# First head's products among the mixture's last transposes, and a split shared output projection

## The chip, the cores and the metric

The kernel runs on one core of a Trainium2 chip. The metric is the time of one execution in device microseconds (us). TensorE multiplies matrices, VectorE and ScalarE work elementwise, GpSimd does some elementwise work and the indirect (gather) transfers, SyncE (SP) issues most other DMAs. Each engine runs its own queue in order and meets the others at semaphores.

## The reference

A graph network of two layers on 1250 nodes with 512 features and 20000 edges:

```
x = x + gnn0(layernorm(x))          # sum over neighbours, linear, batch norm
x = x + moe0(layernorm(x))          # 16 experts, 4 per row: the "mixture"
x = x + gnn1(layernorm(x))          # attention over edges, 8 heads of 64, then W_ff
x = x + moe1(layernorm(x))          # shared SwiGLU (1024) + 8 experts, 2 per row
```

In the last line, with `f` the normalised rows, the shared part is `out = (silu(f A) * (f B)) @ shared_out_w.T + shared_out_b`, and the routed part adds `comb[:, e] * (h_expert @ expert_out_weight[e].T)` for the two chosen experts of a row and `cnt @ expert_out_bias`, where `cnt` counts the choices. Attention needs, for head g, the products of the normalised rows with the head's query and key weights and, for every two heads, with 128 columns of the value weights.

## The kernel before

Rows are handled as ten tiles of 125 (NT), features as four chunks of 128 (DC). Columns of 1250 are cut into three spans of 500, 500 and 250 (SPANS). Each stage is a block of five written-out instruction streams; at its end all engines meet (the barrier, L822 for the mixture). The order of the work is written by hand.

**Drain of the mixture** (`mixture_stage`, L752). After the last expert, VectorE adds the gathered expert rows to X (L999). For the last of four additions per tile it normalises the tile in `NextNorm.vector` (L384 to L391: statistics, reciprocal, XN), with ScalarE's square root between (L401). TensorE transposes the tile in four pieces (`NextNorm.tensor`, L418) into one of four PSUM banks, and ScalarE copies it to XT (L404), in its queue behind the square root of the tile two further on.

**Start of attention** (`attention_stage`, L1126). SP loads the biases BQK, BV, BFF (L1198 to L1200). GpSimd clears half of KLOW (L1229), scales BQK (L1232) and the query half of the first WQK (L1245), then adds BFF to X tile by tile (L1248). TensorE does `project_v(0)`, 40 products of 128 columns (L1457), then `project_qk(0)`, three spans of four products (L1470). VectorE adds the value bias (L1265). For each span ScalarE writes Q and twice KHIGH, rounded (L1374, L1376), and VectorE writes the remainders (L1272, L1274). The first unit's scores (L1484) wait for all of these. WQK and WV are loaded ahead, at the mixture's start (`load_projections`, L1119).

**Shared layer at the end** (`feedforward_stage`, L1541). Chunk j of eight covers 128 of the 1024 hidden columns. For each chunk and span (a unit m = 3j + i) TensorE makes gate and value with 24 products: rounded weights times rounded rows, times the rows' remainders, and the weights' remainders times rounded rows (L2067). Two PSUM banks hold a unit. ScalarE takes the SILU (L1959), VectorE multiplies (L1862) into HIDFIRST (chunks 0, 1) or HIDLATE (2 to 7), unrounded. Chunks 0 and 1 run ahead of the routed experts' loop (L2095), chunks 2 to 7 behind it. Chunk weights come by SP two chunks ahead (L1627); ScalarE rounds them (WINHIGH, L1926), VectorE forms the remainder (WINLOW, L1846). Beside this GpSimd gathers the routed rows (L1718) and VectorE adds them to X (L1893), from chunk 3 on. Then TensorE transposes the counts (L2108), ScalarE copies them to CT (L1994), and for each row tile TensorE does eight full-precision products with WSHARED (2 MB, one load, L1659) and one of CT with the biases (L2117); VectorE adds the result to X (L1907), and SP stores the tile (L1665).

Of the kernel before, what the change touches and what calls it, by code (L numbers as in the profile page):

```python
# [15 lines left out]
N = 1250  # L16
D = 512
# [13 lines left out]
HEADS, DK = 8, 64  # L31
H2 = 1024
# [719 lines left out]
def mixture_stage(nc, k, d):  # L752
# [14 lines left out]
    with ctx:  # L767
# [32 lines left out]
        bank = [pb(f"mbank{i}", [128, 512], F32) for i in range(8)]  # L800
        ybank, tbank, hbank = bank[0:4], bank[4:6], bank[6:8]
        nextnorm = NextNorm(sem, "a", bank[0:4])
# [19 lines left out]
        with nc.Block() as block:  # L822
# [34 lines left out]
            def _(pool):  # L857
# [3 lines left out]
                D1.gpsimd(nc, pool)  # L861

# [201 lines left out]
            def _(pe):  # L1064
# [51 lines left out]
                nextnorm.tensor(nc, k, pe)  # L1116


def load_projections(sp, k, d):  # L1119

    for g in range(2):
        sp.dma_start(k.WQK[g][:, :, :], d["qk_w"][g].rearrange("(c p) f -> p c f", p=128)).then_inc(k.wqk_in[g], 16)
# [3 lines left out]
def attention_stage(nc, k, d):  # L1126
# [6 lines left out]
    SCALE = 1.0 / float(np.sqrt(DK))  # L1133
# [11 lines left out]
    with ctx:  # L1145
        BQK = sb("BQK", [128, HEADS], F32)
        BV = sb("BV", [TP, D], F32)
        BFF = sb("BFF", [TP, D], F32)
# [15 lines left out]
        score = pb("score", [128, 1536], F32)  # L1164
        turn = pb("turn", [128, 1536], F32)
        message = pb("message", [128, 512], F32)
        ff = pb("ff", [128, D], F32)
        bias_in, zeroed_scaled = sem("bias_in"), sem("zeroed_scaled")
        bff_added = sem("bff_added")
        wff_in, wff_high, wff_low = sem("wff_in"), sem("wff_high"), sem("wff_low")  # L1170
        v_mm, v_biased, v_high, v_low = sem("v_mm"), sem("v_biased"), sem("v_high"), sem("v_low")
        proj_mm, qk_high, qk_low = sem("proj_mm"), sem("qk_high"), sem("qk_low")
# [7 lines left out]
        turn_tile = lambda t: turn[0:TP, 512 * (t // 4) + TP * (t % 4):512 * (t // 4) + TP * (t % 4 + 1)]  # L1180

# [9 lines left out]
        with nc.Block() as block:  # L1191
            @block.sync
            def _(sp):
# [3 lines left out]

                sp.dma_start(BQK[:, :], d["qk_b"]).then_inc(bias_in, 16)  # L1198
                sp.dma_start(BV[:, :], d["v_b"].rearrange("(a n) -> a n", a=1).to_broadcast([TP, D])).then_inc(bias_in, 16)
                sp.dma_start(BFF[:, :], d["ff_b"].rearrange("(a n) -> a n", a=1).to_broadcast([TP, D])).then_inc(bias_in, 16)  # L1200
# [27 lines left out]
            def _(pool):  # L1228
                pool.memset(KLOW[DOWN, :].bitcast(F32), 0.0).then_inc(zeroed_scaled, 1)  # L1229
                pool.wait_ge(bias_in, 48)  # L1230
                pool.wait_ge(zeroed_scaled, 1)
                pool.tensor_scalar(BQK[UP, :], BQK[UP, :], -SCALE, None, ALU.mult).then_inc(zeroed_scaled, 1)  # L1232

# [6 lines left out]
                for g in range(HEADS):  # L1240
                    pool.wait_ge(k.wqk_in[g % 2], 16 * (g // 2 + 1))
                    pool.wait_ge(zeroed_scaled, g + 2)
                    if g == 1:
                        pool.wait_ge(bff_added, NT)
# [986 lines left out]
```

## Time and profile before

| what | value |
|---|---|
| three runs, median (lowest to highest) | 1619.76 us (1614.93 to 1622.31) |
| profiled execution, its own time | 1618.82 us |
| its span in the trace | 1617.0 us |
| TensorE matmul busy | 1445.3 us (89%) |
| VectorE busy | 734.7 us (45%) |
| ScalarE busy | 644.2 us (40%) |
| GpSimd busy | 352.6 us (22%) |

The busy share of the span is an average over stages with different limits. The page also cuts the span into 40 slices of 40.4 us with tenths of busy time, and shows for TensorE the clock that was granted, in tenths of full speed. A wait shown in brackets is the engine's idle time ahead of the instruction and what ended it.

### The profile page before, as it was taken

The numbers are of one execution on the slowest core, as the hardware profiler recorded it, in microseconds if no ns is written. First come the engines' busy times: TensorE is split into PE (matmuls) and PEld (weight loads), VectorE is DVE, ScalarE is ACT, GpSimd is POOL, SyncE is SP. The second block draws the span as 40 slices with busy tenths as digits, with TensorE's granted clock in tenths as the row PEclk, the third lists the DMA queues.
The fourth block names the chain that finished last, engine by engine and source line by source line (L and its number), as shares of the span: only waits on it lengthen the run. The fifth ranks groups of instructions, "written<-read, shape, count | busy, mean of one in ns | idle before, by whom it ended". The sixth has DMA issues, their size and how long they took to land. (4 is left out here: it accounts for less than half of the span.)

```text
span 1617.0 us, 23033 instructions
## 1 busy us (share of the span) xinstructions
PE 1445.3 (89%) x7478; PEld 1086.9 (67%) x7479; DVE 734.7 (45%) x1438; ACT 644.2 (40%) x1118; POOL 352.6 (22%) x339
## 2 busy tenths in 40 slices
PE   5996999869999827999999999986999999989998
PEld 3565455637666615887887887875878788778733
DVE  6998330591000354674675674678521222123300
ACT  0134223435555423775675775763311222221100
POOL 0000000024222663011111121100031454753100
PEclk9998999959999967999999999997999999999999
DMA  3000992126666751243343343352043556653111
GB/s 95 0 1 0 392 409 108 64 97 200 213 206 208 222 156 40 26 61 62 41 62 61 50 58 46 54 135 69 11 129 99 189 176 226 197 178 103 54 32 32
DMA packets 114378, 184.44 MB, mean 114 GB/s; under 512 B 23264, under 2 KB 45792, under 8 KB 114305
## 3 DMA queue, kind: packets, MB, share of 16 engines
q0 software_dynamic: 39952, 72.72, 20.6%
q1 hardware_dynamic: 74333, 110.73, 19.8%
q8 instruction: 47, 0.77, 0.2%
q14 instruction: 26, 0.21, 0.0%
q10 hardware_dynamic: 20, 0.00, 0.0%
HBM read 95.01 MB, written 70.41 MB: 102 GB/s over the span
## 5 line engine op out<-in xcount | busy, mean ns | idle before, releaser
L1238 POOL DMA_DIRECT2D X<-OUTS x70 | 59.3, 848 | 364.9 <-ACT OUTS L1389 299.8
L1302 DVE TENSOR_TENSOR PTL<-turn,PTH 125x1000 fp32r<-125x1000 f32 (+1 forms) x160 | 121.9, 803 | 34.6 <-ACT PTH L1402 34.0
L1281 DVE CUSTOM_DVE_ANT_0 PROB<-score,NM 125x1250 f32<-125x1250 f32 x80 | 116.4, 1455 | 16.0 <-PE score L1484 15.9
L1402 ACT ACTIVATE PTH<-turn 125x1000 fp32r<-125x1000 f32 (+1 forms) x160 | 102.0, 691 | 52.4 <-PE turn L1519 52.1
L276 PE MATMUL pA<-hot_src,hot_dst 125*125 125x500 bf16 (+1 forms) x576 | 113.1, 351 | 10.5 <-DVE hot_src L232 10.5
L999 DVE SCALAR_TENSOR_TENSOR X<-RES,m_WEIGHT,X 125x512 f32<-125x512 f32 x40 | 29.9, 751 | 200.4 <-DMA RES<-m_rows_out,m_INDEX 200.4
L1107 PEld LDWEIGHTS mbank<-SLOTST,W 128*128 128x128 f32 x752 | 91.7, 195 | 42.5 <-issue 41.4
L1519 PE MATMUL turn<-IDENT,PROB 125*125 125x125 f32 x800 | 106.4, 282 | 9.5 <-DVE PTL L1302 8.9
L1381 ACT ACTIVATE PROB<-PROB,TOP 125x1250 f32<-125x1250 f32 x80 | 107.2, 1340 | 14.5 <-DVE TOP L1281 13.9
L1519 PEld LDWEIGHTS turn<-IDENT,PROB 125*125 125x125 f32 x800 | 98.9, 195 | 17.9 <-issue 17.4
L1484 PE MATMUL score<-KHIGH,Q 128*125 128x500 f32 (+1 forms) x240 | 89.6, 373 | 22.8 <-DVE TOP L1281 18.3
L1107 PE MATMUL mbank<-SLOTST,W 128*128 128x128 f32 x752 | 94.9, 281 | 14.9 <-issue 11.1
L232 DVE TENSOR_SCALAR hot_src<-nodes,src_e 125x1250 bf16<-125x1250 f16 x192 | 103.8, 541 | 0.0
L276 PEld LDWEIGHTS pA<-hot_src,hot_dst 125*125 125x125 bf16 x576 | 71.2, 139 | 47.8 <-DVE hot_src L232 23.1
L1508 PE MATMUL message<-PTH,VS 125*128 125x250 f32 x400 | 99.2, 284 | 0.0
L1508 PE MATMUL message<-PTL,VS 125*128 125x250 f32 x400 | 97.5, 281 | 0.0
L562 PE MATMUL gbank<-AT,XN 125*128 125x500 f32 (+1 forms) x240 | 86.4, 523 | 9.3 <-PEq L124 9.3
L1114 PE MATMUL mbank<-W,HID 128*128 128x512 f32 x188 | 89.5, 599 | 2.3 <-ACT HID L1043 2.2
L1876 DVE TENSOR_TENSOR SLOW<-fbank,SHIGH 128x512 fp32r<-128x512 f32 x48 | 33.1, 692 | 125.1 <-ACT SHIGH L1969 125.1
L1484 PE MATMUL score<-KLOW,Q 128*125 128x500 f32 (+1 forms) x240 | 83.5, 363 | 0.0
L562 PEld LDWEIGHTS gbank<-AT,XN 125*128 125x128 f32 x240 | 46.2, 193 | 49.3 <-issue 47.6
L1508 PEld LDWEIGHTS message<-PTH,VS 125*128 125x128 f32 x400 | 76.6, 192 | 3.0
(377 smaller groups left out, 2880.8 us busy)
## 6 DMA issues: line engine op xcount, KB each, us to landing
X<-OUTS POOLq DMA_DIRECT2D x70, 250.0 KB, 4.0
W<-w SPq DMA_DIRECT2D x32, 512.0 KB, 4.5
WRAW<-out_w POOLq DMA_DIRECT2D x16, 1024.0 KB, 7.1
f_rows_in<-BLANK SPq DMA_DIRECT2D x2, 7424.0 KB, 51.1
m_rows_out<-BLANK SPq DMA_DIRECT2D x1, 14080.0 KB, 38.5
SLOTS<-f_rows_in SPq DMA_DIRECT2D x50, 256.0 KB, 2.7
m_rows_out<-OUT SPq DMA_DIRECT2D x47, 256.0 KB, 3.4
f_rows_out<-BLANK SPq DMA_DIRECT2D x1, 6912.0 KB, 44.4
```

What stands on the lines that cost most here:

```text
L232: nc.vector.tensor_scalar(hot_src[:, s * N:(s + 1) * N], nodes[:, :], src_e[:, bass.ds(t + s, 1)], None, ALU.is_equal).then_inc(hot_ready, 1)
L276: last = nc.tensor.matmul(blocks5(out), hot_dst[:, s * TP:(s + 1) * TP], five(hot_src[:, s * N + c0:s * N + c0 + w]), start=opening and s ...
L562: last = nc.tensor.matmul(bank[g % 6][:, 0:w], k.XN[:, s, c * 128:(c + 1) * 128], k.AT[:, s, c0:c0 + w], start=s == 0, stop=s == NT - 1)
L1107: last = nc.tensor.matmul(hbank[h][:, 0:HALF_ROWS], W1[p][:, c, h * 128:(h + 1) * 128], SLOTST[:, c, :], start=c == 0, stop=c == DC - 1)
L1114: last = nc.tensor.matmul(ybank[0][:, :], HID[:, h, :], W2[p][:, h, :], start=h == 0, stop=h == HC - 1)
L1281: nc.vector.tensor_tensor_reduce(out=five(PROB[u % 3][:, :]), in0=blocks5(score[0:TP, 0:1280]), in1=five(k.NM[:, u % NT, :]), scale=1.0, s ...
L1302: nc.vector.tensor_tensor(pt_tiles(PTL, u, t0, n), turn_tiles(t0, n), pt_tiles(k.PTH, u, t0, n), ALU.subtract).then_inc(prob_low, 1)
L1381: nc.scalar.activation(PROB[u % 3][:, :], PROB[u % 3][:, :], ACT.Exp, bias=TOP[:, u:u + 1], scale=-1.0, accum_out=DEN[:, u:u + 1]).then_in ...
L1402: nc.scalar.activation(pt_tiles(k.PTH, u, t0, n), turn_tiles(t0, n), ACT.Copy).then_inc(prob_high, 1)
L1484: last = nc.tensor.matmul(blocks5(score[0:TP, col:col + w * 256 // 250]), Q[:, t * TP:(t + 1) * TP], five(K[:, c0:c0 + w]), start=part == ...
L1508: last = nc.tensor.matmul(message[:, 0:2 * TP], VS[:, q, h, :], P[p % 2][:, q, :], start=q == 0 and part == 0, stop=q == NT - 1 and part == 1)
L1519: last = nc.tensor.transpose(turn_tile(t), PROB[u % 3][:, t * TP:(t + 1) * TP], k.IDENT[0:TP, 0:TP])
```

## The change

First, `project_v(0)` and `project_qk(0)` leave the attention stage. A function `project_first(t)` is called behind each of NextNorm's transposes, one tile back, with the value products of tile t and, behind tiles 3, 7 and 9, the query/key products of a span. They go to the PSUM banks `score` (values) and the last part of `turn`, `message`, `ff` (query/key), which are now shared by both stages; the transposes have two banks instead of four. The evictions stay in the attention stage. The bias loads move into `load_projections`, and GpSimd's scaling of BQK and WQK[0] to the mixture's start.

Second, the shared output projection is done in two halves of four chunks, each with three rounded-part products in place of one full-precision product. The first half, with the counts' bias, stands between chunks 3 and 4, the second behind chunk 7. ScalarE writes HIDHIGH and VectorE HIDLOW for every unit (HIDFIRST is split in a block), and both split the weight halves. Part 0 is added to X before chunk 4. The additions of routed rows move from chunks 3 to 7 to chunks 4 to 7, five in each. From chunk 4 on the units rotate through three pairs of banks (`place`).

```
+                def project_first(t):
+
+                    pe.wait_ge(nextnorm.taken, t + 1)
+                    if t == 0:
+                        pe.wait_ge(k.wv_in, 16)
+                        pe.wait_ge(k.scaled, 2)
+                    i = t // 4
+                    for c in range(DC):
+                        last = nc.tensor.matmul(bank[i][0:TP, 128 * (t % 4):128 * (t % 4 + 1)], k.XT[:, c, t * TP:(t + 1) * TP], k.WV[:, c, :],
+                                                start=c == 0, stop=c == DC - 1)
+                    if t in (3, 7, 9):
+                        last.then_inc(k.v_mm, 1)
+                        c0, w = SPANS[i]
+                        for c in range(DC):
+                            last = nc.tensor.matmul(bank[5 + i][:, 0:w], k.WQK[0][:, c, :], k.XT[:, c, c0:c0 + w], start=c == 0, stop=c == DC - 1)
+                        last.then_inc(k.proj_mm, 1)
+
+                nextnorm.tensor(nc, k, pe, project_first)
...
+        def place(m):
+            return (ER + m) % 3 if m < 6 else 1 + m % 2 if m < 3 * HP else m % 3
...
+                sp.dma_start(WSHARED[:, :, :], woutv[0][:, 0:HP, :]).then_inc(shared_in, 16)
                 for j in range(4, HC):
                     sp.wait_ge(in_mm, 6 * (j - 1))
                     load_win(j)
+                    if j == HP:
+                        sp.wait_ge(shared_low, 1)
+                        sp.dma_start(WSHARED[:, :, :], woutv[0][:, HP:HC, :]).then_inc(shared_in, 16)
...
+                def late_rows(j):
+
+                    for i, (c0, w) in enumerate(SPANS):
+                        m = 3 * j + i
+                        dve.wait_ge(silu_done, m + 1)
+                        dve.wait_ge(in_mm, 2 * m + 2)
+                        nc.vector.tensor_tensor(SILU[m % 2][:, 0:w], SILU[m % 2][:, 0:w], bank[2 * place(m) + 1][:, 0:w], ALU.mult).then_inc(hid_done, 1)
+                        dve.wait_ge(late_high, m - 5)
+                        nc.vector.tensor_tensor(HIDLOW[:, j % HP, c0:c0 + w], SILU[m % 2][:, 0:w], HIDHIGH[:, j % HP, c0:c0 + w],
+                                                ALU.subtract).then_inc(late_low, 1)
...
                 chunk_low(2)
+                for j in range(2):
+                    split_first(j)
                 for j in range(2, HC):
                     if j + 1 < HC:
                         chunk_low(j + 1)
-                    shared_rows(j)
...
+                    late_rows(j)
+                    if j in (2, HP):
+                        split_weights(j // HP)
+                    if j == HP - 1:
+                        add_shared(0)
+                        dve.wait_ge(shared_added, NT)
+                    if j >= HP:
+                        for n in range(NT * TOP2 * (j - HP) // HP, NT * TOP2 * (j - HP + 1) // HP):
                             add_back(n)
                 dve.wait_ge(back_added, NT * TOP2)
...
+                add_shared(1)
...
+                def late_rows(j):
+
+                    for i, (c0, w) in enumerate(SPANS):
+                        m = 3 * j + i
+                        act.wait_ge(in_mm, 2 * m + 1)
+                        if m < 8:
+                            act.wait_ge(hid_done, m - 1)
+                        else:
+                            act.wait_ge(late_low, m - 7)
+                        nc.scalar.activation(SILU[m % 2][:, 0:w], bank[2 * place(m)][:, 0:w], ACT.Silu).then_inc(silu_done, 1)
+                        act.wait_ge(hid_done, m + 1)
+                        nc.scalar.activation(HIDHIGH[:, j % HP, c0:c0 + w], SILU[m % 2][:, 0:w], ACT.Copy).then_inc(late_high, 1)
...
+                        elif m < 3 * HP:
+                            pe.wait_ge(hid_done, m - 2 if j < 2 else m - 1)
                         else:
-                            pe.wait_ge(hid_done, m - 2 if j < 2 else m - 1)
+                            pe.wait_ge(cnt_copied, 3)
+                            pe.wait_ge(shared_added, NT)
+                            if m >= 3 * HP + 3:
+                                pe.wait_ge(hid_done, m - 2)
...
+                def shared_out(part):
+
+                    pe.wait_ge(shared_low, part + 1)
+                    for t in range(NT):
+                        pe.wait_ge(late_low, 3 * HP * (part + 1) - 6 - 2 + t * TP // 500 if t * TP < 1000 else 3 * HP * (part + 1) - 6)
+                        if t < 4:
+                            pe.wait_ge(hid_done, 3 * HP * (part + 1) - 1 + t // 2)
+                        if NT * part + t >= 4:
+                            pe.wait_ge(shared_added, NT * part + t - 3)
+                        for j in range(HP):
+                            for n, (rows, weights) in enumerate(((HIDHIGH, SHAREDHIGH), (HIDHIGH, SHAREDLOW), (HIDLOW, SHAREDHIGH))):
+                                last = nc.tensor.matmul(bank[2 + t % 4][0:TP, :], rows[:, j, t * TP:(t + 1) * TP], weights[:, j, :],
+                                                        start=j == 0 and n == 0, stop=part == 1 and j == HP - 1 and n == 2)
+                        if part == 0:
+                            if t == 0:
+                                pe.wait_ge(cnt_copied, 3)
+                            last = nc.tensor.matmul(bank[2 + t % 4][0:TP, :], CT[:, t * TP:(t + 1) * TP], EB[:, :], start=False, stop=True)
+                        last.then_inc(shared_mm, 1)
```

## Rows read from the trace of the kernel before

**Rows 1.** The page's 40 slices of the span, TensorE's granted clock in tenths.
```profile
PEclk9998999959999967999999999997999999999999
```

**Rows 2.** The chain that ended last, in order of time: start us, us, what.
```profile
1289.64 2.76 PE fy L2095 x12
...
1444.00 85.20 PE fbank L2067 x432
...
1529.85 1.01 PE fbank L2108 x8
...
1538.99 7.06 PE fbank L2114 x16
...
1610.94 1.06 PE fbank L2117 x2
1612.03 0.69 DVE X L1907
```

**Rows 3.** Timeline of TensorE, drain to second scores: start, us, operation, idle before.
```profile
611.01 1.09 PE L418 MATMUL mbank<-IDENT,XN 125*128 125x125 f32 x4 [1.14 <-DVE XN L391]
613.25 1.93 PE L418 MATMUL mbank<-IDENT,XN 125*128 125x125 f32 x8 [1.14 <-DVE XN L391]
616.12 10.95 PE L1457 MATMUL score<-WV,XT 128*125 128x128 f32 x80 [0.94 <-PEq L822]
626.90 8.56 PE L1470 MATMUL score<-XT,WQK 128*128 128x500 f32 x24
638.58 0.47 PE L1484 MATMUL score<-KHIGH,Q 128*125 128x500 f32 x1 [3.12 <-DVE KLOW L1274]
...
641.51 0.78 PE L1484 MATMUL score<-KHIGH,Q 128*125 128x500 f32 x1 [1.56 <-DVE TOP L1281]
...
645.59 0.78 PE L1484 MATMUL score<-KHIGH,Q 128*125 128x500 f32 x1 [1.64 <-DVE TOP L1281]
```

**Rows 4.** Windows: length, busy of PE, PEld, DVE, ACT, POOL, clock, DMA share, GB/s.
```profile
302.00:304.00 2.00, 2.00 (x16) 2.00 (x16) 1.20 (x4) 1.57 (x5) 0.00 (x0) 0.82 0.33 120
618.00:620.00 2.00, 2.00 (x11) 2.00 (x11) 0.00 (x0) 0.00 (x0) 0.00 (x0) 0.50 0.28 71
620.00:622.00 2.00, 2.00 (x20) 2.00 (x19) 0.00 (x0) 0.00 (x0) 0.00 (x0) 0.96 0.64 194
640.00:642.00 2.00, 0.49 (x1) 0.50 (x2) 1.45 (x2) 0.51 (x1) 0.00 (x0) 0.66 0.00 0
```

**Rows 5.** Timelines of ScalarE and VectorE, eviction of the first head's queries and keys.
```profile
630.55 0.67 ACT L1374 ACTIVATE Q<-score,BQK 64x500 fp32r<-64x500 f32 x1 [14.74 <-PE score L1470]
...
637.95 0.48 DVE L1274 SCALAR_TENSOR_TENSOR KLOW<-score,BQK,KHIGH 64x250 fp32r<-64x250 f32 x1
```

**Rows 6.** Timeline of GpSimd, start of the mixture and start of attention.
```profile
354.54 1.16 POOL L870 DMA_INDIRECT SLOTS<-m_rows,WHO  x1 [27.73 <-DVE TAIL L971]
...
623.59 0.26 POOL L1232 TENSOR_SCALAR BQK<-BQK 64x8 f32<-64x8 f32 x1 [6.04 <-DMA BFF<-ff_b]
...
624.83 12.28 POOL L1248 TENSOR_TENSOR X<-X,BFF 125x512 f32<-125x512 f32 x10
```

**Rows 7.** Timeline of GpSimd in chunk 4, two of its gathers.
```profile
1479.40 2.16 POOL L1718 DMA_INDIRECT RES<-f_rows_out,f_INDEX  x1 [0.30 <-issue]
1481.87 1.20 POOL L1718 DMA_INDIRECT RES<-f_rows_out,f_INDEX  x1 [0.31 <-issue]
```

**Rows 8.** Single lines: count, duration in ns (least, median, most), first and last start.
```profile
L1408 ACT ACTIVATE WFFH<-WFF x8: 613/620/621, 642.8 to 1053.7; 128x512 fp32r<-128x512 f32 x8
...
L1309 DVE TENSOR_TENSOR WFFL<-WFF,WFFH x8: 691/692/696, 643.5 to 1054.3; 128x512 fp32r<-128x512 f32 x8
...
L1335 DVE TENSOR_TENSOR WEXLOW<-WEX,WEXHIGH x4: 2259/2275/2293, 1085.5 to 1112.0; 128x2048 fp32r<-128x2048 f32 x4
```

**Rows 9.** Timeline of VectorE in chunks 4 and 5: product of a unit, routed additions.
```profile
1485.28 0.67 DVE L1862 TENSOR_TENSOR HIDLATE<-SILU,fbank 128x500 f32<-128x500 f32 x1 [4.21 <-PE fbank L2067]
...
1488.42 3.31 DVE L1893 SCALAR_TENSOR_TENSOR X<-RES,f_WEIGHT,X 125x512 f32<-125x512 f32 x4
```

More of the change, by code:

```diff
@@ L799, in mixture_stage @@
         D1 = Sorted(nc, k, ctx, "m_", R1, TOP1)
-        bank = [pb(f"mbank{i}", [128, 512], F32) for i in range(8)]
+        bank = [k.score[:, 512 * i:512 * (i + 1)] for i in range(3)] + [k.turn[:, 512 * i:512 * (i + 1)] for i in range(3)] + [k.message[:, :], k.ff[:, :]]
         ybank, tbank, hbank = bank[0:4], bank[4:6], bank[6:8]
-        nextnorm = NextNorm(sem, "a", bank[0:4])
+        nextnorm = NextNorm(sem, "a", bank[3:5])
         w_ready = [sem(f"w_ready{p}") for p in range(2)]
@@ L861, in _ @@
                 D1.gpsimd(nc, pool)
+                pool.wait_ge(k.bias_in, 48)
+                pool.tensor_scalar(k.BQK[0:DK, :], k.BQK[0:DK, :], -SCALE, None, ALU.mult).then_inc(k.scaled, 1)
+                pool.wait_ge(k.wqk_in[0], 16)
+                pool.tensor_scalar(k.WQK[0][:, :, 0:DK], k.WQK[0][:, :, 0:DK], -SCALE, None, ALU.mult).then_inc(k.scaled, 1)
                 pool.wait_ge(D1.table_done, 1)
@@ L1180, in attention_stage, with projected @@
         turn_tile = lambda t: turn[0:TP, 512 * (t // 4) + TP * (t % 4):512 * (t // 4) + TP * (t % 4 + 1)]
+        def projected(g, i, half, w):
+            bank = (turn[:, 1024:1536], message, ff)[i] if g == 0 else score[:, 512 * i:512 * (i + 1)]
+            return bank[half, 0:w]
         def turn_tiles(t0, n):
@@ L1373, in qk_first @@
                         act.wait_ge(proj_mm, 3 * g + i + 1)
-                        nc.scalar.activation(Q[UP, c0:c0 + w], score[UP, 512 * i:512 * i + w], ACT.Identity, bias=BQK[UP, g:g + 1]).then_inc(qk_high, 1)
+                        nc.scalar.activation(Q[UP, c0:c0 + w], projected(g, i, UP, w), ACT.Identity, bias=BQK[UP, g:g + 1]).then_inc(qk_high, 1)
                         for half in (DOWN, UP):
-                            nc.scalar.activation(KHIGH[half, c0:c0 + w], score[DOWN, 512 * i:512 * i + w], ACT.Identity,
+                            nc.scalar.activation(KHIGH[half, c0:c0 + w], projected(g, i, DOWN, w), ACT.Identity,
                                                  bias=BQK[DOWN, g:g + 1]).then_inc(qk_high, 1)
@@ L2109, in _ @@
                     last.then_inc(cnt_turned, 1)
-                for t in range(NT):
-                    if t >= 4:
-                        pe.wait_ge(shared_added, t - 3)
-                    for j in range(HC):
-                        nc.tensor.matmul(bank[2 + t % 4][0:TP, :], HID(j, t * TP, TP), WSHARED[:, j, :], start=j == 0, stop=False)
-                    if t == 0:
-                        pe.wait_ge(cnt_copied, 3)
-                    nc.tensor.matmul(bank[2 + t % 4][0:TP, :], CT[:, t * TP:(t + 1) * TP], EB[:, :], start=False, stop=True).then_inc(shared_mm, 1)
+                shared_out(0)
+                for j in range(HP, HC):
+                    shared_rows(j)
+                shared_out(1)
 def runs(numbers):
@@ L2176, in program @@
             k.WV = graph.enter_context(nc.sbuf_tensor("WV", [128, DC, 128], F32))
+            k.BQK = graph.enter_context(nc.sbuf_tensor("BQK", [128, HEADS], F32))
+            k.BV = graph.enter_context(nc.sbuf_tensor("BV", [TP, D], F32))
+            k.BFF = graph.enter_context(nc.sbuf_tensor("BFF", [TP, D], F32))
+            k.score, k.turn, k.message, k.ff = (graph.enter_context(nc.psum_tensor(n, [128, w], F32))
+                                                for n, w in (("score", 1536), ("turn", 1536), ("message", 512), ("ff", 512)))
             before = nc.snapshot_sems()
```

127 lines of the change are left out of this document (69 added, 58 removed).

## The prediction

> **What bounds the kernel now.** I read the page first: of the 40 slices of TensorE's granted clock, slices 14 and 15 (566 to 647 us) read 6 and 7 among nines [rows 1]. They are the end of the mixture and the start of attention, where the first half of the change works. Next the chain that ended last, in order of time. Its tail is nearly all TensorE: 85.20 us of shared input products (chunks 2 to 7), 1.01 us of transposes for the counts, then ten row tiles of output products at 7.06 us and 1.06 for the bias, and one VectorE addition of 0.69 us at 1612.03 [rows 2]. TensorE sets the end there, so what it saves between 1529 and 1612 us comes off the span. For the drain I read TensorE's timeline: four transposes (1.09 us) every 2.24 us, idle between them for VectorE's next normalised tile; then all of the first head's value products (10.95 us) and query/key products (8.56); the first scores at 638.58 [rows 3]. The last transposes end at 615.18, so 23.4 us lie between them and the scores, 19.5 of them products that TensorE had room to begin earlier.
>
> **Drain of the mixture: what moves.** TensorE's new order is transposes(t), then V(t-1), the value products of the tile before; behind tiles 3, 7 and 9 also a span of query/key products. The load: eight transposes took 1.93 us at half clock, 0.96 a tile [rows 3]. The clock was 0.50 (1.2 GHz) in the first four us of the value products, then 0.96 and 1.00 (2.4 GHz) [rows 4]. Their 80 instructions (two for each product) ran from 616.12 to 626.90, 3.9 us of it at half clock: 3.9/2f + 6.88/f = 80 gives f = 0.110 us, so V(t) is 8f = 0.88 us, 1.77 at half clock. A tile asks 0.96 + 1.77 = 2.73 us at half clock, above VectorE's 2.24. So TensorE is busy without a gap from the second tile (597.6), as it was before the rise at about 620; in 302 to 304 the clock also rose with transposes among the products [rows 4]. I let it rise about 602. At full clock a tile asks 0.5 + 0.88 = 1.4 us and TensorE catches up. Walking on, with 3.42 us for a query/key span of 500 columns and 1.72 for that of 250 (8.56 over 2.5): tile 4's transposes at 604.3, V(3) to 605.7, span 0 to 609.1, tiles 5 to 8 with V(4) to V(7) to 614.6, span 1 to 618.0, transposes 9, V(8) and V(9) to 620.3, span 2 to 622.0. A rise that comes only 4 us into span 0 makes this 625.5. I take 623, where it was 635.5.
>
> Does this hold VectorE up? Its next tile needs ScalarE's square root, queued behind ScalarE's copy of the transposes two tiles back. Transposes may lag 3.6 us (two periods less 0.85) before that bites; tile 5, behind span 0, lags 2.6. So no, unless the clock is low at that point. Two transpose banks instead of four suffice: the copy of tile t-2 is over before row tile t is normalised.
>
> What becomes late next is the eviction, which products covered before. Behind the stage barrier (TensorE waited 0.94 us there, part of it for a ScalarE copy [rows 3]; I take 0.3 of 0 to 0.94) ScalarE does Q (0.67) and two KHIGH copies as long for each span: 2.07 with the gaps, again 2.07, and 1.45 for the short one, 5.6 us; VectorE's last two subtractions take 1.0 behind that, to 638.43, with 0.1 ahead of them, and scores start 0.15 later [rows 3, 5]. VectorE's value additions lie beside ScalarE's first span. Behind the products come 0.3 + 5.6 + 1.08 + 0.15 = 7.1 us, where it was 3.1. Scores start at 623 + 7.1 = 630.1: **-8.5 us**. TensorE idles those 7.1 us. Before, after 3.1 us idle, one group of scores and 1.6 idle, the clock was 0.66 in 640 to 642 [rows 4], and from one unit's scores to the next it took 2.93 us before the fall and 4.08 behind it [rows 3]. I count the first unit at half clock: +1.15. Net **-7.3 us**; ends -5 (late rise) and -9.5 (early rise, no penalty).
>
> Waits: GpSimd's scaling of BQK and WQK[0] stood behind a 6.04 us wait for the bias loads [rows 6], with the value additions behind it. It moves to the start of the mixture, ahead of a GpSimd idle of 27.73 us [rows 6], with three more loads on SP (about 1 us of issue) ahead of WQK: all of it fits there, 0. GpSimd's bias additions keep their distance from the barrier and have no early reader: 0.
>
> The Trainium skill, "SBUF — State Buffer", section "Who interferes with whom", says that a VectorE instruction with two SBUF inputs and a GpSimd instruction that reads SBUF take turns. In this trace a GpSimd gather that began inside such a VectorE subtraction took 2.16 us, and the next one 1.20 [rows 7]. VectorE's WFF subtraction, which ran clear of GpSimd's bias additions before, would now stand among them; by that rule the sum would be up to one such addition (12.28 / 10 = 1.2 us [rows 6]) worse.
>
> **Shared output: what is removed and added.** Removed: from the end of the input products (1529.20) to the end of the last bias product (1612.00) 82.8 us, ten tiles x (7.06 + 1.06) = 81.2 among it; a tile's eight full-precision products are 16 instructions of 0.43 us there. Added: per tile two groups of 12 rounded-part products. The nearest row is the routed experts' group with the same 512 moving columns: 12 in 2.76 us [rows 2]; 125 stationary columns instead of 128. First half: 2.76 + 1.06 + 0.18 (what 7.06 leaves over 16 x 0.43, the turn between forms) = 4.0, x 10 = 40. Second half, without bias: 27.6. Transposes 1.2. Between the halves chunk 4 waits until VectorE has added all ten tiles, so TensorE stands for one addition and two semaphores: 0.69 + 0.15 = 0.85. Sum 69.7: **-13.1 us**. Bounds: 2.73 to 2.84 a group and a stand of 0.8 to 2 us give -14 to -11.
>
> New work of the other engines [rows 8]: a two-input subtraction of 512 columns 0.69, of 2048 2.28, so 1.45 for HIDFIRST's 1250 and 1.22 for a chunk's 1024; a ScalarE copy of 512 columns 0.62, so at most 1.5 for 1250 and 2.5 for a weight half. The splits of HIDFIRST lie under chunk 2: VectorE's part for chunk 2 stands ahead of them, and its first product is wanted only a unit (5.5 us) later. A chunk takes 85.20/6 = 14.2 us. In it VectorE has products 0.67 + 0.67 + 0.42, as much again for low parts, 1.22 for the next chunk's weights, and five additions at 3.31/4 = 0.83 [rows 9]: 8.9 us, in chunk 4 with the weight split 11.2. There its first product of chunk 5 is about 5 us late, but from chunk 4 on three bank pairs rotate and TensorE wants it 8.3 us behind its time. SP's load of the second weight half waits for VectorE's split within chunk 3 and stands ahead of WIN(5), which waits for chunk 3's end anyway: 0. Output stores come every 2.8 us instead of 8.1; 250 KB in that time is 91 GB/s. The tail behind the last addition (1612.03 to 1617.0) I leave, up to +0.5.
>
> **Sum.** -7.3 - 13.1 = -20.4. The profiled execution took 1618.82 (span 1617.0 and 1.8 around it), so 1598.4; the runs' median 1619.76 is 0.9 above it. I say 1598.
>
> **Rivals.**
> (B) The head start is lost: clock, evictions or the WFF turn let attention start no sooner, and only the second part pays: 1618.8 - 13.1 = 1605.7. For it: the first scores wait for ScalarE and VectorE anyway. Against: 19.5 us of products alone. 0.14.
> (C) The clock stays at 0.50 through the denser drain. From 597.6: nine transpose groups 8.6, ten V 17.7, query/key 17.1, to 641.0; scores at 648.1, 9.5 later than before; with the second part -3.6: 1615.2. Cases between fill 1606 to 1615. Against: both rises in rows 4 came in such work. 0.06.
> (D) The other side. In chunks 2 and 3 two bank pairs alternate and unit m waits for the product of m-2, later for m-3. The new path SILU 0.62, product 0.67, copy 0.62, low part 0.69, four semaphores 0.2 is 2.8 us a unit. If the queues leave it open on all 18 units it costs 50: 1618.8 - 20.4 + 50 = 1648; it decides from 20.4/18 = 1.1 us a unit on. Against: VectorE now idles 4.21 us ahead of a unit's product [rows 9]. 0.04.
>
> **Chances.** Forecast (1592 to 1605) 0.76; B 0.14, C 0.06, D 0.04. The range reaches over B and to the low ends (-9.5, -14, less 2 of scatter): 1592 to 1608. About 0.5% (8 us) is what a measurement of this kernel tells from no change; faster by more are the forecast, B and a third of C, 0.92; within 0.04; slower 0.04.
>
> **What would show it.** Right: value products between transposes from 598 us on, clock 1.00 by 606; products end between 621 and 626; scores 7 to 8 us behind them; groups of 12 output products at 2.8 us, one TensorE wait of about 0.9 us between the halves, no wait inside chunks. Wrong: clock 0.50 behind 610, a TensorE wait over 1 us for a product or low part inside a chunk, output groups above 3 us.

## The result, and the profile after

The changed kernel took 1600.46 us (median of 4 runs, 1594.88 to 1602.47) against 1618.1 us for the kernel before in the same session (4 runs, 1614.93 to 1622.31): a ratio of 0.9884, 95% interval 0.9849 to 0.9919. The same comparison measured again with more runs (e0 below: 21 of the kernel before, 6 of the changed one) gave 0.9869 (0.9844 to 0.9894). The forecast was 1598 us. The profiled execution was the fastest of its four, 1594.88 us (span 1592.7).

The two profiled spans differ by 24.3 us, more than the medians do. The table cuts these two profiles and those of all experiments below at seven places. The places are the starts, in the timelines, of: SP's first load of the mixture, the first transposes of its drain, the first scores, the first transposes of probabilities (the turn), the first product of the routed experts, the first input product of chunk 2, and VectorE's last addition. Each column is the time from the place before it, in us.

```
kernel            to mixture  to drain  to scores  to turn  to experts  to chunk 2  to last add
before                324.52    270.85      43.21     9.25      480.17      316.00       168.03
after                 320.13    271.17      33.89    11.18      479.86      316.92       154.54
e1_drain_only         324.42    270.79      33.91    11.16      481.77      315.85       167.03
e2_split_only         323.46    272.00      44.13    10.31      480.05      315.39       155.81
e0_both               324.30    269.28      33.91    11.17      482.12      316.29       156.98
e3_halves_full        320.20    269.63      33.91    11.15      479.51      315.87       167.31
e4_no_stand           323.82    271.68      33.89    11.18      480.78      315.11       154.52
e5_warm               323.69    270.93      33.90     9.96      481.45      315.83       155.67
e6_no_low             323.30    273.29      33.91    11.16      482.34      315.15       156.96
e7_early              324.11    275.30      31.23    12.67      482.02      315.94       154.52
e8_late_adds          324.34    267.92      33.90    10.31      483.81      318.53       156.09
e9_early_fixed        323.73    268.67      30.39    11.54      483.17      318.01       154.27
e10_all               325.32    270.54      30.39     9.49      480.35      318.38       154.67
e11_all_warm          324.30    269.84      30.38     9.50      483.23      315.51       153.39
```

The change touches the third, fourth and last columns: -9.32, +1.93 and -13.49, together -20.9 us. Another 4.4 us of the pair's difference lie ahead of the mixture, where nothing was changed. The granted clock shows what most of them are: in the graph part, from 254 to 262 us, it read 0.62 and 0.53 before and 1.00 and 1.00 after, and the unchanged repeat of the changed kernel (e0_both) had 0.58 and 0.57 there and reached the mixture at 324.30. That gap belongs to the execution, not to the change; a comparison of two single profiles would have booked it as gain. The touched columns scatter too. In e0, the same program as after, the last column is 156.98, and the three together are 18.4 us below those of the kernel before, not 20.9. From the mixture to its drain the eight kernels with the change's program there took 267.9 to 273.3 us.

TensorE's timeline of the kernel after, from the first transposes of the drain to the transposes of probabilities (start, us, operation, idle before it); it answers to [rows 3]:

```profile
591.30 1.10 PE L419 MATMUL turn<-IDENT,XN 125*128 125x125 f32 x4 [22.81 <-DVE XN L392]
...
594.42 1.91 PE L1130 MATMUL score<-WV,XT 128*125 128x128 f32 x8
...
598.95 1.04 PE L1130 MATMUL score<-WV,XT 128*125 128x128 f32 x8
600.24 0.65 PE L419 MATMUL turn<-IDENT,XN 125*128 125x125 f32 x4 [0.25 <-DVE XN L392]
...
601.60 3.52 PE L1136 MATMUL turn<-XT,WQK 128*128 128x500 f32 x8
...
616.13 1.85 PE L1136 MATMUL ff<-XT,WQK 128*128 128x250 f32 x8
625.19 0.75 PE L1506 MATMUL score<-KHIGH,Q 128*125 128x500 f32 x1 [7.21 <-DVE KLOW L1295]
...
629.17 0.78 PE L1506 MATMUL score<-KHIGH,Q 128*125 128x500 f32 x1 [1.56 <-DVE TOP L1302]
...
634.12 0.78 PE L1506 MATMUL score<-KHIGH,Q 128*125 128x500 f32 x1 [2.51 <-DVE TOP L1302]
...
636.37 2.30 PE L1541 MATMUL turn<-IDENT,PROB 125*125 125x125 f32 x10
```

The value products (L1130) now stand between the transposes, where [rows 3] had one block of 80 at 616.12, and the query/key products (L1136) end at 617.98, 26.7 us after the first transposes. Then TensorE idles 7.21 us where it idled 3.12. The third row of scores waits longer for VectorE than it did (2.51 us, against 1.64 at 645.59 in [rows 3]). The granted clock (windows: length, busy of PE, PEld, DVE, ACT, POOL, clock, DMA share, GB/s), which answers to [rows 4]:

```profile
596.00:598.00 2.00, 2.00 (x11) 2.00 (x11) 1.90 (x6) 0.65 (x2) 0.81 (x1) 0.50 0.65 166
598.00:600.00 2.00, 1.99 (x17) 1.80 (x15) 1.90 (x5) 0.54 (x3) 0.00 (x0) 0.91 0.45 155
600.00:602.00 2.00, 1.76 (x13) 1.56 (x14) 1.90 (x6) 0.54 (x2) 0.00 (x0) 1.00 0.04 15
...
626.00:628.00 2.00, 1.61 (x5) 1.06 (x4) 0.35 (x1) 0.00 (x0) 2.00 (x2) 0.50 0.00 0
```

It rises from 1.2 to 2.4 GHz between 598 and 600, among products and transposes, and is back at 1.2 GHz for the first scores, behind the 7.21 us of idle time. The end of the kernel, in the chain of waits (start us, us, what); it answers to [rows 2]:

```profile
1433.15 29.26 PE fbank L2159 x144
1462.41 0.86 PE fbank L2218 x8
...
1499.54 2.99 PE fbank L2204 x12
1502.53 1.06 PE fbank L2209 x2
1503.60 0.02 issue
1503.62 0.70 DVE X L1950
1504.32 0.14 issue
1504.45 55.17 PE fbank L2159 x288
1559.62 28.04 PE fbank L2204 x120
1587.66 0.02 issue
1587.69 0.69 DVE X L1950
```

A row tile's group of twelve takes 2.98 us (2.99 here) and its bias product 1.05; ten tiles and the second half's 28.04 us take the place of ten tiles at 7.06 + 1.06. From chunk 2 to the last product the only step of the chain that is not TensorE's is the wait for VectorE's tenth addition, 1503.60 to 1504.45. It is called the stand below.

### The profile page after: what moved, and what is told of

Its sections match the earlier page's. It is cut to its first block and busy times, and to the rows that moved or that the text cites. A ratio compares the mean times of both kernels' runs of the same rounds, so it can differ in the third digit from the quotient of the medians.

```text
span 1592.7 us, 23283 instructions
## 1 busy us (share of the span) xinstructions
PE 1420.7 (89%) x7558; PEld 1093.0 (69%) x7559; DVE 759.8 (48%) x1470; ACT 659.6 (41%) x1140; POOL 353.2 (22%) x339
## 3 DMA queue, kind: packets, MB, share of 16 engines
q0 software_dynamic: 39952, 72.72, 20.9%
## 5 line engine op out<-in xcount | busy, mean ns | idle before, releaser
L1119 PE MATMUL score<-W,HID 128*128 128x512 f32 x188 | 89.3, 597 | 3.3 <-ACT HID L1048 3.2
L2030 ACT ACTIVATE SHIGH<-fbank 128x512 fp32r<-128x512 f32 x48 | 28.6, 598 | 120.6 <-PE fbank L2172 120.6
L1530 PEld LDWEIGHTS message<-PTL,VS 125*128 125x128 f32 x400 | 76.4, 191 | 2.9
```

The lines of the kernel that those rows point to most:

```text
L1530: last = nc.tensor.matmul(message[:, 0:2 * TP], VS[:, q, h, :], P[p % 2][:, q, :], start=q == 0 and part == 0, stop=q == NT - 1 and part == 1)
```

## Experiments

All ratios are to the kernel before, measured on the same chip in the same session, with 95% intervals. Line numbers shift by a few between kernels.

**The two halves apart, and both again.** e1 has the mixture's drain of the change alone, on the kernel before; e2 has the shared output alone; e0 is the whole change unaltered.

```diff
 e1, on the kernel before:
-                nextnorm.tensor(nc, k, pe)
+                nextnorm.tensor(nc, k, pe, project_first)
...
 e2, on the kernel before:
+                shared_out(0)
+                for j in range(HP, HC):
+                    shared_rows(j)
+                shared_out(1)
```

> Only the first half of the change: the first head's products among the mixture's last transposes; the shared output stays as it was. My theory: the time from the drain's first transposes to the first scores falls from 43.2 us (595.37 to 638.58) to 34 (33.9 in the profile of the whole change), and about 2 us of it are given back because the scores begin at half clock: the first transposes of probabilities come 7.5 us earlier relative to the drain. The final stage is unchanged (chunk 2 to last addition 168.0 us). Time about 7 us below before. Rival (the drain's gain exists only together with the second half, or is lost in attention): time as before, and the last transposes of probabilities no earlier relative to the drain.

> Only the second half: the shared output in two halves with rounded parts; drain and attention as before. My theory: from the first product of chunk 2 to the last addition 154.5 instead of 168.0 us, time 13 to 14 us below before; drain 43.2 as before. Rival (ScalarE's and VectorE's new work stands in TensorE's way somewhere before, e.g. at the end of the routed loop): the stretch falls by 13.5 but the time by clearly less.

> The whole change again, beside its two halves on one chip. If the halves are independent its gain is the sum of theirs, 20 to 22 us; the first measurement gave 18 between medians with a spread of 7 in each. Rival (the halves disturb each other): clearly less than the sum. In its trace again: the start of the mixture within some us of 324, which no edit touches; that the profile of the change was 4.4 us ahead there would then be scatter of the graph stage's clock.

Measured: e1 1611.86 us, ratio 0.9956 (0.9939 to 0.9974); e2 1606.97, 0.9921 (0.9898 to 0.9944); e0 1599.37, 0.9869 (0.9844 to 0.9894); the kernel before 1618.62 (21 runs). The halves save 6.8 and 11.7 us, 18.4 in all, and together 19.3: within the intervals they add up. In e1 the drain-to-scores and scores-to-turn columns are those of the whole change; in e2 the last column (155.81) lies between those of after and e0. Its drain to scores, with the program of the kernel before, is 44.13 where that had 43.21: the clock still read 0.50 from 620 to 622, where it read 0.96 in [rows 4], and the value products took 11.87 us, not 10.95. Rival B of the prediction (the head start is lost) is out by e1.

**Order or form?** e3 keeps the two halves, but forms each chunk's part of the output with the one full-precision product of the kernel before, in place of three rounded-part products.

```diff
-                            for n, (rows, weights) in enumerate(((HIDHIGH, SHAREDHIGH), (HIDHIGH, SHAREDLOW), (HIDLOW, SHAREDHIGH))):
-                                last = nc.tensor.matmul(bank[2 + t % 4][0:TP, :], rows[:, j, t * TP:(t + 1) * TP], weights[:, j, :],
...
+                            last = nc.tensor.matmul(bank[2 + t % 4][0:TP, :], HIDHIGH[:, j, t * TP:(t + 1) * TP].bitcast(F32), SHAREDHIGH[:, j, :].bitcast(F32),
```

> The whole change, but with one full-precision product per chunk and row tile on the rounded parts (the products with the low parts are left out), so two groups of 8 instructions per tile in place of two of 12. All splits on ScalarE and VectorE and the order stay. My theory: the output groups cost what the instructions cost: 4 products x 2 x 0.43 = 3.5 us instead of 2.8 to 3.0, ten tiles and two halves: 11 to 13 us over the whole change; the final stretch comes out near before's 168 less the 0.7 of the old wait, plus the stand of 0.9. Rival (the gain came from the order in halves, the output being spread over the stage): time within 3 us of the whole change.

Measured: 1611.53 us, 0.9956 (0.9939 to 0.9973), and 167.31 us from chunk 2 to the last addition, where before took 168.03 and e1 167.03. The chain of e3:

```profile
1502.49 3.63 PE fbank L2203 x8
1506.11 1.06 PE fbank L2208 x2
...
1508.04 55.17 PE fbank L2159 x288
1563.21 34.35 PE fbank L2203 x80
```

3.63 us in place of 2.98 a half tile, 34.35 in place of 28.04. Splitting the output in time gains nothing that this can measure; the second half's gain is the form of the product. The time of e3 is that of e1.

**The stand between the halves.** e4 lets chunk 4's products start without waiting for all ten additions; only later ones wait.

```diff
-                            pe.wait_ge(shared_added, NT)
+                            if m > 3 * HP:
+                                pe.wait_ge(shared_added, NT)
```

> The whole change, but the first unit of chunk 4, whose pair of banks no output tile uses, no longer waits for VectorE's last addition. My theory: TensorE's stand of about 0.9 us between the halves goes, and with it the dip of the granted clock that follows it in some runs (1508 to 1516 us in the repeated run of the change: 0.84, 0.73; none in its first profile; six chunks' second part 56.7 against 55.2 us). From chunk 2 to the last addition 153.6 instead of 154.5 (no dip) or 157.0 (dip). Rival (the dip has nothing to do with the stand): 154 to 157 as before, and a dip below 1.00 between the halves.

Measured: 1599.69 us, 0.9883 (0.9849 to 0.9916), no difference that the times can tell. The chain shows the stand gone (the last bias product of the first half ends and the 288 products begin, 55.13 us), yet from chunk 2 to the last addition it is 154.52 us, as in the profile after, and not the 153.6 expected: in this execution the 144 products of chunks 2 and 3 took 30.16 us instead of 29.26: the clock read 0.52 from 1438 to 1442, up to 5.5 us behind their start, where in the kernel after it read 0.99 and 1.00 from 4.9 us behind it. So the stand costs its 0.85 us in the chain, perhaps more, and the times can't tell. The window of e4, then two of e0, behind its stand of 0.83 us:

```profile
1438.00:1442.00 4.00, 4.00 (x12) 3.20 (x11) 2.23 (x2) 0.48 (x2) 2.69 (x2) 0.52 0.57 191
```

```profile
1508.00:1512.00 4.00, 3.13 (x11) 2.25 (x11) 1.91 (x2) 0.00 (x0) 0.00 (x0) 0.84 0.02 4
1512.00:1516.00 4.00, 4.00 (x15) 3.27 (x14) 0.00 (x0) 0.59 (x1) 0.00 (x0) 0.73 0.00 0
```

In e0 the 288 products of chunks 4 to 7 took 56.71 us, 1.5 more. Of nine profiles with the stand, four (e0, e2, e6, e8) show this dip and 56.7 us, five (after, e3, e5, e7, e9) 55.17; of the three without it (e4, e10, e11) none does, 55.13 each. With three profiles that is a hint, not proof.

**VectorE's new low parts.** e6 leaves out VectorE's subtractions that form the low parts of chunks 2 to 7; the third product uses the high part in their place.

```diff
-                        nc.vector.tensor_tensor(HIDLOW[:, j % HP, c0:c0 + w], SILU[m % 2][:, 0:w], HIDHIGH[:, j % HP, c0:c0 + w],
-                                                ALU.subtract).then_inc(late_low, 1)
+                        dve.sem_inc(late_low, 1)
```

> The whole change without VectorE's low parts of the hidden units of chunks 2 to 7 (left out: 18 subtractions; the third product of each group reads the rounded part instead). TensorE's work and every wait of TensorE stay. My theory: these subtractions lie wholly beside TensorE, so from chunk 2 to the last addition it stays 154.5 to 157.0 us and the time that of the change within 1 us. Rival (the path SILU, product, copy, low part holds TensorE up here and there): the stretch is shorter by more than 1 us than the shortest with them, 154.5.

Measured: 1599.53 us, 0.9868 (0.9835 to 0.9902), chunk 2 to the last addition 156.96 us against 156.98 in e0 (both with the dip). They cost nothing that shows. Nor did TensorE wait inside a chunk in the profile after, where its only wait behind the start of chunk 2 is the stand. Rival D is out.

**The clock behind the evictions.** e5 puts seven unused products ahead of the first scores, in TensorE's idle time.

```diff
+                for i in range(7):
+                    nc.tensor.matmul(turn[:, 0:500], k.IDENT[:, :], k.XT[:, i % DC, 0:500], start=True, stop=True)
```

> The whole change, with seven products more on TensorE at the start of attention (identity times the transposed rows into a bank that nothing reads, 7 x 0.86 = 6 us at full clock), beside the evictions for which it stood idle 7.2 us. They compute nothing that is used. My theory: the idle time lets the clock fall and costs about 2 us; with the products in it the first units' scores take 1.4 instead of 2.1 us, and from the first scores to the first transposes of probabilities it is 9.2 us or less instead of 11.2; scores start no later. Rival (what the first units lose is the turn with GpSimd's bias additions on VectorE): 11.2 us stays, with the clock at 1.00.

Measured: 1598.5 us, 0.9868 (0.9839 to 0.9897). TensorE's timeline of e5:

```profile
628.52 0.47 PE L1506 MATMUL score<-KHIGH,Q 128*125 128x500 f32 x1 [0.77 <-issue]
...
631.47 0.49 PE L1506 MATMUL score<-KHIGH,Q 128*125 128x500 f32 x1 [1.56 <-DVE TOP L1302]
...
636.24 0.78 PE L1506 MATMUL score<-KHIGH,Q 128*125 128x500 f32 x1 [3.37 <-DVE TOP L1302]
```

The first two units run at 2.4 GHz (2.95 us from one to the next, where it was 3.98), then the clock falls for the third: scores-to-turn 9.96 us, 1.2 less than in the change, where 9.2 or less was expected. Both theories of the expectation hold a part: VectorE's first WFF subtraction took 1.38 us here too, not the 0.69 of the kernel before (the next experiment). So the clock's share in what the change loses between scores and turn is about 1 us, and the unused products move the fall rather than removing it. In the time it can't be told. Nor is all of that share the change's: e2, with the drain of the kernel before and 3.12 us of idle time ahead of its scores as there, had its first unit at 1.2 GHz (0.75 us for the first product where [rows 3] have 0.47):

```profile
639.59 0.75 PE L1484 MATMUL score<-KHIGH,Q 128*125 128x500 f32 x1 [3.12 <-DVE KLOW L1274]
```

**GpSimd's bias additions.** In the change GpSimd's ten additions X + BFF run from 619.84 to 632.15 and into VectorE's first WFF subtraction, which began at 631.13. e8 makes them wait for VectorE.

```diff
-                        pool.wait_ge(zeroed_scaled, 1)
+                        pool.wait_ge(wff_low, 1)
+                        pool.wait_ge(v_low, 1)
                         for t in range(NT):
                             pool.tensor_tensor(k.X[:, t, :], k.X[:, t, :], BFF[:, :], ALU.add).then_inc(bff_added, 1)
```

> The whole change, with GpSimd's ten additions of the FF bias to X waiting until VectorE has formed the first WFFL and the first VS, instead of running beneath them (12.3 us of additions from 619.84 us in the changed kernel's trace). Theory A: the first WFFL subtraction took 1.56 us there, against 0.69 before, because it and GpSimd's additions, both with all operands in SBUF, held each other up; expected: the first WFFL back at 0.69 to 0.71, first scores to first transposes of probabilities 10.3 us where it was 11.2, later stages as they were (first transposes to experts 480), and a total of 0 to 1 us less, which the times can't tell from none. Rival B: the length of WFFL has another cause (the cold start of that stage, ScalarE's writing of WFFH just before it); then it stays above 1.4 us with the additions moved. Rival C: the additions, moved beneath the masks of units 2 to 4, take their price there: WFFL at 0.69, but the first unit's transposes to the experts 1 to 2 us longer.

The additions and the subtraction of the kernel after, in the timelines of GpSimd and VectorE:

```profile
619.84 12.31 POOL L1269 TENSOR_TENSOR X<-X,BFF 125x512 f32<-125x512 f32 x10
```

```profile
631.13 1.56 DVE L1330 TENSOR_TENSOR WFFL<-WFF,WFFH 128x512 fp32r<-128x512 f32 x1 [2.02 <-ACT WFFH L1429]
```

the same one of e8, and GpSimd's timeline of e8:

```profile
632.10 0.69 DVE L1331 TENSOR_TENSOR WFFL<-WFF,WFFH 128x512 fp32r<-128x512 f32 x1 [2.01 <-ACT WFFH L1430]
```

```profile
638.64 12.42 POOL L1270 TENSOR_TENSOR X<-X,BFF 125x512 f32<-125x512 f32 x10 [17.92 <-DVE VS L1338]
```

0.69 again, and 10.31 us from scores to turn, as expected. e2 bears it out from the other side: its additions end at 638.51, before its scores at 639.59, its subtraction takes 0.69, and from scores to turn it is 10.31 too. In time: 1598.98 us, 0.9881 (0.9861 to 0.9900), not told from the change. The step from first transposes to experts is 483.8 us here, the longest seen, but e9 and e11 show 483.2, the one without and the other with the later additions, and e10, with them, 480.4; whether the moved additions cost something there stays open.

**Evictions in the mixture.** e7 moves the first head's evictions (V plus bias, high and low parts of Q and K) into the mixture's streams of ScalarE and VectorE, so that they run between the products.

```diff
-                nextnorm.scalar(nc, k, act)
+                nextnorm.scalar(nc, k, act, lambda t: first_high(0) if t == NT else None)
+                first_high(1)
+                first_high(2)
```

> The whole change, and the first head's evictions (ScalarE's Q and KHIGH, VectorE's values and low parts) moved into the drain too, each as soon as its products stand. My theory: what is late behind the products is the row of evictions, 7.2 us; with two of three spans done by then it is barrier, the short span's 1.45 and 1.0 us and little more: scores 3 to 4.5 us earlier, drain to scores 29.5 to 31 instead of 33.9. The idle time of 3 us may or may not let the clock fall: to the first transposes of probabilities 9 to 11 us. Rival (ScalarE's square roots and with them VectorE's tiles are held up by the evictions): drain to scores over 33.

Measured: 1604.42 us, 0.9916 (0.9886 to 0.9946), 4 to 5 us above the medians of the change. The intervals just touch, but its lowest run, 1602.98, is above the medians of e4, e5 and e6 in the same session. TensorE's row shows the new wait, ScalarE's rows two more (TensorE's timeline, then ScalarE's):

```profile
630.64 0.75 PE L1538 MATMUL score<-KHIGH,Q 128*125 128x500 f32 x1 [4.55 <-POOL KLOW L1283]
```

```profile
339.32 1.28 ACT L1045 ACT_TABLE_LOAD   x1 [19.41 <-POOL WQK L866]
...
634.82 1.28 ACT L1434 ACT_TABLE_LOAD   x1 [7.24 <-DVE TOP L1334]
```

TensorE waits for GpSimd's zeroing of KLOW, which stood behind the barrier. ScalarE waited for the scaled weights at the start of its stream of the mixture: its table load came 15.2 us after the start of the mixture, where e0 had it at the start, and its Exp 16.5 us after (10.4 in e0). The last row is the table load for Exp, which the change has in its idle time at 624.02 and which e7 has behind the first mask. e9 mends the three together, so their single shares are not shown; e10 adds e8's and e4's edits; e11 adds two unused products ahead of the barrier to e10.

```diff
 e9, on e7:
+                    if i == 0:
+                        act.wait_ge(k.bias_in, 48)
+                        act.wait_ge(k.scaled, 2)
...
+                    if i == 0:
+                        nc.scalar.activation(first_exp[:, :], k.EPSQ[0:1, 0:1], ACT.Exp)
...
-                pool.memset(KLOW[DOWN, :].bitcast(F32), 0.0).then_inc(zeroed_scaled, 1)
+                pool.wait_ge(k.scaled, 3)
+                pool.sem_inc(zeroed_scaled, 1)
```

> The whole change, with the first head's evictions (V plus bias, high and low parts of Q and K) moved out of the attention's stream into the mixture's, as in the run with early evictions, but with the three flaws of that run's trace mended: ScalarE asks for the scaled bias and weights just ahead of its first Q eviction and not at the start of the mixture, GpSimd zeroes its half of KLOW behind its last gather instead of behind the barrier, and ScalarE loads its table for Exp by an Exp of one element in its 2.1 us gap behind the first Q and K evictions. Theory A (those three and nothing else cost the gain): drain to first scores 30.0 us (31.2 with early evictions, 33.9 in the whole change), first scores to first transposes 11.2 us (12.7 and 11.2), begin of the mixture's Exp about 10 us after its start (16.5 and 10.1), and 3 to 4 us less than the whole change in all, a ratio to the kernel before of 0.984 to 0.987. Rival B: the barrier, not the evictions, sets the start: 1 us or less of the 3.9 is kept, the total unchanged.

> The mended early evictions, the later bias additions and no stand between the halves of the shared output, in one kernel. If each acts by itself: drain to first scores 30.0, to first transposes 10.3 (in all 40.3 where the whole change has 45.1), chunk 2 to the last addition 154 to 155 us, and 1593 to 1595 us in all, a ratio to the kernel before of 0.982 to 0.985. Rival: the gains overlap or are given back further on (the experts and the graph part follow their own pace): within 1 us of the whole change, 1598 to 1600.

> The kernel with all three edits, and beside them two unused products (identity by XT, 128x500, into a PSUM bank that nobody reads) at the end of TensorE's stream of the mixture, in its idle time ahead of the barrier. Theory: a shorter idle time ahead of the first scores (about 1.6 us in place of 3.3) leaves the granted clock at 1.00 for the first unit's scores, 0.39 us a product instead of 0.62: 1 us from first scores to first transposes, of which some comes back as a clock that falls later; 0 to 1 us in all. Rival: the clock is at 1.00 for those scores even without the two products, because the idle time is now short; then both kernels show 0.39 and the same time.

Measured: e9 1596.52 us, 0.9862 (0.9840 to 0.9884); e10 1593.72, 0.9849 (0.9825 to 0.9873); e11 1593.32, 0.9852 (0.9831 to 0.9872); e8 of the same session 0.9881 (0.9861 to 0.9900). Drain to scores is 30.39 us in e9 and e10 (30.0 expected), Exp again 10.1 us after the start of the mixture. Rival B of e9, which allowed at most 1 us of gain, is out, but the barrier is the bound now: what ends TensorE's wait in the row of e10 below is GpSimd's queue behind it (POOLq), no longer an eviction. e9's WFF subtraction stretched too (1.69 us), hence 11.54 to the turn; e10's took 0.69. TensorE's timeline of e10:

```profile
626.25 0.47 PE L1545 MATMUL score<-KHIGH,Q 128*125 128x500 f32 x1 [3.37 <-POOLq L1289]
...
629.32 0.78 PE L1545 MATMUL score<-KHIGH,Q 128*125 128x500 f32 x1 [1.71 <-DVE TOP L1341]
```

Here the first unit ran at 2.4 GHz behind 3.37 us of idle time, and in e9 at 1.2 GHz behind the same 3.37; e11's 1.70 us left it at 2.4 GHz and its total as in e10. e10 and e11 alone look as e11's rival said, but e9 shows that the same idle time can end either way, so the two theories are not told apart, and the unused products bring nothing that shows. e10 is the best version: from drain to turn 39.9 us where the change has 45.1 and the kernel before 52.5. Its median is 5.7 and 6.7 us below the two of the unaltered change, its ratio 0.0020 and 0.0035 (3 to 6 us); the intervals overlap, so against the change the gain is likely but not settled, and against the kernel before it is.

## Why the prediction came out, and where it missed

1. Products in the drain: said to end 27.6 us after the first transposes (623 less 595.4), ended after 26.7. By the profile's own time that is 617.98, outside the 621 to 626 named as a sign, because the drain itself began 4.1 us earlier. The rise of the clock was put 6.6 us behind them and came at about 7.1 (0.91 in 598 to 600). The last transposes, said to move to 22.6 us after the first, stood there. The query/key span took 3.52 us (said 3.42).
2. What becomes late next: 7.21 us of idle time, said 7.1, ended by the KLOW subtraction as said. Scores came 9.3 us nearer to the drain, said 8.5.
3. The clock behind it: 3.98 us from the first unit's scores to the second's where it was 2.93, +1.05, said +1.15. Half clock in the first unit came in all seven profiles with 7.21 us of idle time, but also in two of four with 3.1 to 3.4 (e2 and e9; not in before and e10), so the kernel before may pay it in some executions as well.
4. **The step that missed** is "GpSimd's bias additions keep their distance from the barrier and have no early reader: 0". They have no early reader, but they have a neighbour. Scores, masks and the WFF subtraction moved forward to them, and the subtraction took 1.56 us instead of 0.69: +0.87, which e8 takes back. The Trainium skill, "SBUF — State Buffer", section "Who interferes with whom", says that a VectorE instruction with two SBUF inputs and a GpSimd instruction that reads SBUF take turns. The trace agrees with it: 1.56 us beside the additions, 0.69 clear of them. The prediction had worked out up to 1.2 us for this case and left it out of its sum. The gain of 9.32 less 1.05 less 0.87 is 7.4 us; the sum said 7.3, so this miss and the 0.8 of point 2 cancelled: that the net gain was hit is luck.
5. Shared output: from the end of chunk 3's products to the last addition, without the products of chunks 4 to 7, 70.1 us (transposes 1.07, ten tiles 40.1, stand 0.85, second half 28.1), said 69.7. The group of twelve took 2.98 alone and 2.80 in the run of 120; said 2.76 plus 0.18. In the last column's 13.49 are also 0.8 us less of input products (84.43 against 85.20), which e1, with this stage as before, shows as well (84.20). Not foreseen was the clock's dip behind the stand, 1.5 us in four of nine profiles, nor that the clock rises later at the start of chunk 2 in five of twelve, about 1 us. The kernel before shows such a late rise too (0.50 and 0.80 in the 8 us from 1444), so it is not the change's. By the two the last column scatters from 154.3 to 157.0 with one and the same program text there.
6. Said 0 and found 0: GpSimd's scaling at the start of the mixture (it waited 11.39 us for the loads, ended at 335.34, and GpSimd's next 14.93 us were idle), the low parts (e6), SP's loads, the tail (5.01 us, was 4.97). Inside the chunks TensorE waited for nothing but the stand.
7. The total: sum -20.4; -20.9 in the touched columns of the pair, -18.4 with e0's profile in place of after; -17.6, -19.3 and -18.4 (halves) in medians. The agreement of the sum with the first pair is in part luck, as that execution had neither the dip nor the late rise; the interval of e0, 17 to 25 us, holds the sum. Put on the runs' median of 1619.76 the sum gives 1599.4 and not 1598; the changed kernel took 1600.46 and 1599.37.

## What to carry over

Price a move by what it brings together, not only by who waits for it: work that cost nothing where it stood (here GpSimd's additions) costs its neighbour when the neighbour moves onto it. When products are pulled ahead into a gap, the evictions behind them become the path; they can follow the products into the earlier stage, but each wait, table load and memset then has to be placed anew, or the gain turns into a loss (e7 against e9). And cut both profiles at the borders of the change before subtracting: 4.4 of 24.3 us here came from ahead of the change, most of them with a clock dip in a stage that nobody touched.

## What the runs showed of the hardware

- A full-precision product of 512 columns in two instructions of 0.43 us each took more of TensorE than three rounded-part products: 3.63 us a group of eight instructions against 2.98 for twelve, and 34.35 against 28.04 us for ten groups in a row, e3 against the change.
- The granted clock in this program differs from run to run at the same instruction: behind 3.1 to 3.4 us of idle time the first scores ran at half clock in e2 and e9 and at full clock in before and e10, and in the graph part it dipped in some executions and not in others. The stand of about 0.85 us was followed by a dip in four profiles of nine; that it is the cause is not shown.
- VectorE and GpSimd on SBUF: the first WFF subtraction took 0.69 us in the five profiles where GpSimd's additions stood clear of it (before, e2, e8, e10, e11) and 1.38 to 1.69 us in the nine where they met. GpSimd's ten additions took 12.28 to 12.46 us clear of the subtraction, 12.29 to 12.31 where only their end met it (after, e0, e1, e3, e4, e6), and 12.78 to 12.81 where it fell among them (e5, e7, e9). So the larger part of the price fell on VectorE, 0.7 to 1.0 us, and about half a microsecond at most on GpSimd.
